# Earlier LayerNorm application and a hand-over between two phases without barrier or reload, in a linear-attention and mixture-of-experts layer

### Which function is being tuned?

```python
# B, N, C = 4, 4096, 1024; 32 heads of 32; 8 experts, hidden size 4096, top 4
x = x + attn(layernorm(x))
x = x + ffn(layernorm(x))

def attn(x):
    q, k, v = split(x @ W_qkv.T)
    q, k = relu(q), relu(k)
    v = concat(v, ones)                    # one more row
    vk = einsum('bhdn,bhne->bhde', v, k)   # over all 4096 tokens
    out = einsum('bhde,bhen->bhdn', vk, q)
    out = out[:, :, :-1] / (out[:, :, -1:] + 1e-15)
    return out @ W_proj.T + b_proj

def ffn(x):
    w = softmax(x @ router_w); w, idx = top_k(w, 4); w = w / w.sum()
    h = gelu(x @ up_w[e])                  # for every expert e
    return sum(w[e] * (h @ down_w[e]) for e in idx)
```

### What was edited?

Four things are edited. The step that applied the first LayerNorm and computed q is cut in two, and the first half (`s1_finish`) is issued before the output projection of the tile before. The two y tiles are kept in SBUF beyond phase B, and phase C reads them in place of y_pair: it begins with the pair of tiles 2 and 3, which are still there, and goes through the pairs back and forth, so that each half expert begins with the resident pair and reloads only the other, as two loads of one tile each. The barrier between B and C gives way to single waits: the up weights (in the buffer w1, which held the q and output projection weights) are loaded after the last output projection, the down weights after the last statistics matmuls of the second LayerNorm. Waits on PSUM banks and on reused buffers in phase C follow the new order of tiles. Debug code that never ran is deleted.

```diff
+        y2 = [Ecm(nc.sbuf_tensor(f"y2_{i}", [128, 4096], BF16)) for i in range(2)]
         with ExitStack() as bctx:
...
-            y2 = [Eb(nc.sbuf_tensor(f"y2_{i}", [128, 4096], BF16)) for i in range(2)]
...
+                EB[("projmm", t)] = st.n
...
-            def s1_apply_qproj(t):
+            def s1_finish(t):
                 tbar("bcast1")
                 EB[("abc1", t)] = ln_bcast(EB[("ab1", t)], ps[3], ps[4],
                                            None, None, half=0)
...
                 bank_r(ps[3], sv, EB[("xln1", t)])
                 bank_r(ps[4], sv, EB[("xln1", t)])
+
+            def s1_qproj(t):
                 tbar("q")
                 nc.tensor.wait_ge(sv.sem, EB[("xln1", t)])
...
                     s2a_attn(i - lg_attn); maybe_bar('s2a_attn')
+                if 0 <= i - lg_s1q < NT:
+                    s1_finish(i - lg_s1q)
                 if 0 <= i - lg_prep < NT:
                     s2b_prep(i - lg_prep); maybe_bar('s2b_prep')
                 if 0 <= i - lg_proj < NT:
                     s2a_proj(i - lg_proj); maybe_bar('s2a_proj')
                 if 0 <= i - lg_s1q < NT:
-                    s1_apply_qproj(i - lg_s1q); maybe_bar('s1_apply_qproj')
+                    s1_qproj(i - lg_s1q); maybe_bar('s1_apply_qproj')
...
-        phase_barrier()
+        ev_b_end = {"st": st.n, "sv": sv.n, "sc": sc.n, "sy": sy.n, "sg": sg.n}
...
-            y_pair = Ec(nc.sbuf_tensor("y_pair", [128, CCH * 1024], BF16))
...
             for s in range(2 * E):
                 if s >= 1:
                     nc.gpsimd.wait_ge(st.sem, ev_up_used[s - 1])
+                else:
+                    nc.gpsimd.wait_ge(st.sem, ev_projmm_last)
...
                 if s >= 1:
                     nc.gpsimd.wait_ge(st.sem, ev_dn_used[s - 1])
+                else:
+                    nc.gpsimd.wait_ge(st.sem, ev_stats2mm_last)
...
                 if s == 0:
                     nc.tensor.wait_ge(sc.sem, ev_gates_done)
-                for tp2 in range(2):
+                    nc.tensor.wait_ge(sv.sem, ev_y_last)
+                    EB_C["resident"] = 1
+                res = EB_C["resident"]
+                firstseg = True
+                for k, tp2 in enumerate([res, 1 - res]):
                     t0, t1 = 2 * tp2, 2 * tp2 + 1
-                    if (s, tp2) == (0, 0):
-                        nc.sync.wait_ge(sy.sem, ev_y_all_st)
-                    nc.sync.wait_ge(st.sem, EB_C.get("ypair_free", 0))
-                    sy.dma(nc.sync,
-                        AP(y_pair, 0, [[CCH * 1024, 128], [1024, CCH], [1, 1024]]),
-                        AP(yscr, tp2 * 1024, [[TOK, 128], [128 * TOK, CCH], [1, 1024]]))
-                    nc.tensor.wait_ge(sy.sem, sy.n)
+                    if k == 1:
+                        if EB_C.get("first_ys", True):
+                            nc.sync.wait_ge(sy.sem, ev_y_all_st)
+                            EB_C["first_ys"] = False
+                        nc.sync.wait_ge(st.sem, EB_C["yfree"])
+                        for j in (t0, t1):
+                            sy.dma(nc.sync,
+                                AP(y2[j % 2], 0, [[4096, 128], [512, CCH], [1, 512]]),
+                                AP(yscr, j * 512, [[TOK, 128], [128 * TOK, CCH], [1, 512]]))
+                        nc.tensor.wait_ge(sy.sem, sy.n)
+                        EB_C["resident"] = 1 - res
...
                     c_up(s, t1)
-                    EB_C["ypair_free"] = st.n
+                    if k == 0:
+                        EB_C["yfree"] = st.n
                     c_down(s, t0)
                     c_down(s, t1)
```

More of the change, by code:

```diff
@@ L501, in s2a_attn @@
                                         EPS_ATTN, None, ALU.add)
[L502 to L530, removed]
                 vguard()
@@ L536, in s2a_attn @@
                 bank_r(ps[0], sv, ev_rn)
[L537 to L550, removed]
                 tbar("attn")
@@ L654, in s1_apply_qproj @@
                                            EB[("abc1", t)])
[L655 to L668, removed]
                 if t + 1 < NT:
@@ L704, in s2b_stats @@
                 EB[("stats2mm", t)] = st.n
[L705 to L720, removed]
             def s2b_finish(t):
@@ L736, in s2b_finish @@
                 EB[("yst", t)] = sy.n
[L737 to L749, removed]
             def s2c_router(t):
@@ L824, in s2c_router @@
                     EB[("gt", t)] = sv.inc(li)
[L825 to L836, removed]
             def s2c_gtp(t):
@@ L893, in build_program @@
             ev_y_all_st = EB[("yst", NT - 1)]
+            ev_projmm_last = EB[("projmm", NT - 1)]
+            ev_stats2mm_last = EB[("stats2mm", NT - 1)]
+            ev_y_last = EB[("y", NT - 1)]
+            ev_router_last = EB[("routermm", NT - 1)]
             dump("gates_fm", gates_fm[:, :], (8, TOK), BF16)
@@ L919, in c_gate @@
                 e = s // 2
-                kprev = (s, t - 2) if t >= 2 else (s - 1, NT - 2 + t)
-                if kprev in ev_gee:
+                kprev = EB_C.get(("gprev", t % 2))
+                EB_C[("gprev", t % 2)] = (s, t)
+                if kprev is not None and kprev in ev_gee:
                     nc.tensor.wait_ge(sc.sem, ev_gee[kprev])
+                bank_w(ps[4 + t % 2])
                 li = nc.tensor.matmul(
@@ L929, in c_gate, with c_up @@
                 nc.scalar.wait_ge(st.sem, ev_g)
-                if (kprev[0], kprev[1], HCH - 1) in ev_gh:
+                if kprev is not None and (kprev[0], kprev[1], HCH - 1) in ev_gh:
                     nc.scalar.wait_ge(sv.sem, ev_gh[(kprev[0], kprev[1], HCH - 1)])
+                if EB_C.get("first_ge", True):
+                    nc.scalar.wait_ge(sv.sem, ev_b_end["sv"])
+                    EB_C["first_ge"] = False
                 li = nc.scalar.copy(ge2[t % 2][:, :], ps[4 + t % 2][:, 0:512])
                 ev_gee[(s, t)] = sc.inc(li)
-            def c_up(s, t):
+                bank_r(ps[4 + t % 2], sc, ev_gee[(s, t)])
+            def c_up(s, t, first=False):
+                ysrc = lambda cc: y2[t % 2][:, cc * 512:(cc + 1) * 512]
                 for hc in range(HCH):
-                    if t == 0 and hc % 4 == 0:
+                    if first and hc % 4 == 0:
                         nc.tensor.wait_ge(sg.sem, EB_C["up_parts"][hc // 4])
                     bk = ps[hc % 2]
+                    bank_w(bk)
                     pv = (s, t, hc - 2) if hc >= 2 else (
@@ L949, in c_up @@
                                   cc * 2048 + (hc + 1) * 128],
-                            y_pair[:, cc * 1024 + (t % 2) * 512:
-                                   cc * 1024 + (t % 2 + 1) * 512],
+                            ysrc(cc),
                             start=(cc == 0), stop=(cc == CCH - 1))
@@ L962, in c_up @@
                         nc.vector.wait_ge(sc.sem, ev_gee[(s, t)])
-                        nc.vector.wait_ge(st.sem, ev_acc.get(
-                            ((s, t - 2) if t >= 2 else (s - 1, NT - 2 + t), "dnmm"), 0))
+                        nc.vector.wait_ge(st.sem, EB_C.get(("ghfree", t % 2), 0))
                     li = nc.vector.tensor_tensor(
@@ L973, in c_down @@
                 for oc in range(CCH):
-                    if t == 0 and oc % 2 == 0:
+                    if EB_C.pop("dn_first_pending", None) == (s,) and False:
+                        pass
+                    if EB_C.get("dn_first") == (s,) and oc % 2 == 0:
                         nc.tensor.wait_ge(sg.sem, EB_C["dn_parts"][oc // 2])
                     bk = ps[2 + oc % 2]
+                    bank_w(bk)
                     pv = (s, t, oc - 2) if oc >= 2 else (
@@ L995, in c_down @@
                     ev_acc[(s, t, oc)] = sv.inc(li)
-                ev_acc[((s, t), "dnmm")] = st.n
+                    bank_r(bk, sv, ev_acc[(s, t, oc)])
+                EB_C[("ghfree", t % 2)] = st.n
                 ev_dn_used[s] = st.n
@@ L1029, in build_program @@
                     nc.tensor.wait_ge(sc.sem, ev_gates_done)
-                for tp2 in range(2):
-                    t0, t1 = 2 * tp2, 2 * tp2 + 1
-                    if (s, tp2) == (0, 0):
-                        nc.sync.wait_ge(sy.sem, ev_y_all_st)
-                    nc.sync.wait_ge(st.sem, EB_C.get("ypair_free", 0))
-                    sy.dma(nc.sync,
-                        AP(y_pair, 0, [[CCH * 1024, 128], [1024, CCH], [1, 1024]]),
-                        AP(yscr, tp2 * 1024, [[TOK, 128], [128 * TOK, CCH], [1, 1024]]))
-                    nc.tensor.wait_ge(sy.sem, sy.n)
+                    nc.tensor.wait_ge(sv.sem, ev_y_last)
[3 more added lines that the diff above has]
+                for k, tp2 in enumerate([res, 1 - res]):
+                    t0, t1 = 2 * tp2, 2 * tp2 + 1
+                    if k == 1:
[9 more added lines that the diff above has]
+                        EB_C["resident"] = 1 - res
+                    if firstseg:
+                        EB_C["dn_first"] = (s,)
                     c_gate(s, t0)
```

(7 more changed lines are left out.)

### What does the profiler show before the change?

One profiled execution on the slowest core, in us unless ns is written; L12 is line 12 of the kernel. 1 busy time (PEld: TensorE's weight loads), 2 busy tenths in 40 slices (PEclk: granted clock), 3 DMA queues, 4 the chain that ended last, 5 costly groups with the idle time before them and its releaser, 6 DMA issues.

```text
span 4502.1 us, 48673 instructions; the slowest of 8 cores (4493.4 to 4502.1 us)
## 1 busy us (share of the span) xinstructions
PE 4095.6 (91%) x18704; PEld 1816.7 (40%) x18704; DVE 1114.4 (25%) x2373; ACT 833.8 (19%) x1398; POOL 146.9 (3%) x153
## 2 busy tenths in 40 slices
PE   5994654299999999999999999999999999999989
PEld 2441211144444444444444444444444444444434
DVE  2333344512222222222222222222222222222212
ACT  1331211111111111111111111111111111111111
POOL 0000000000000000000000000000000000000000
PEclk8997766599999999999999999999999999999999
DMA  5121110153333333333333332323242424242421
GB/s 81 29 47 24 34 40 27 54 85 57 57 57 57 57 57 57 57 57 57 57 56 61 53 64 49 66 47 66 47 70 43 74 39 75 38 75 38 79 72 38
DMA packets 264160, 247.06 MB, mean 55 GB/s; under 512 B 3584, under 2 KB 220800, under 8 KB 263936
## 3 DMA queue, kind: packets, MB, share of 16 engines
q0 software_dynamic: 217552, 155.22, 24.3%
q1 hardware_dynamic: 46384, 88.74, 5.9%
HBM read 386.57 MB, written 12.58 MB: 89 GB/s over the span
## 4 chain that ended last, share of the span: by engine, by line
PE 89%; DVE 5%; DMA 4%; issue 1%; ACT 1%; DVEq 0%; ACTq 0%; SPq 0%; POOLq 0%
PE ps L983 39%; PE ps L946 39%; PE ps L312 5%; PE ps L685 1%; DMA xf32h<-xT 1%; DMA w<-upw 1%; DMA wqkv<-wqkvT 1%; PE ps L154 1%; PE ps L614 1%; DVE qp L563 0%; DMA xbfA<-xT 0%; PE ps L158 0%; PE ps L923 0%; DVE gcmp L784 0%; PE ps L341 0%
## 5 line engine op out<-in xcount | busy, mean ns | idle before, releaser
L946 PE MATMUL ps<-y_pair,w 128*128 128x512 bf16 x8192 | 1785.8, 380 | 7.8 <-DMA w<-upw 7.8
L983 PE MATMUL ps<-gh,dn_bf 128*128 128x512 bf16 x8192 | 1773.3, 379 | 0.0
L946 PEld LDWEIGHTS ps<-y_pair,w 128*128 128x128 bf16 x8192 | 797.6, 98 | 979.5 <-issue 32.3
L983 PEld LDWEIGHTS ps<-gh,dn_bf 128*128 128x128 bf16 x8192 | 801.6, 98 | 966.5
L957 ACT ACTIVATE gt<-ps 128x512 bf16<-128x512 f32 x1024 | 611.5, 597 | 1166.8 <-PE ps L946 1164.5
L965 DVE TENSOR_TENSOR gh<-gt,ge 128x512 bf16<-128x512 bf16 x1024 | 435.2, 425 | 1422.5 <-ACT gt L957 1422.5
L991 DVE TENSOR_TENSOR acc<-acc,ps 128x512 f32<-128x512 f32 x512 | 351.7, 687 | 1401.0 <-PE ps L983 1401.0
L932 ACT CAST ge<-ps 128x512 bf16<-128x512 f32 x64 | 37.3, 584 | 1734.8 <-PE ps L923 1734.8
L312 PE MATMUL ps<-wqkv,xlnA 128*128 128x512 bf16 x1024 | 232.0, 385 | 22.6 <-DMA wqkv<-wqkvT 15.3
L312 PEld LDWEIGHTS ps<-wqkv,xlnA 128*128 128x128 bf16 x1024 | 98.7, 99 | 147.6 <-issue 38.8
L58 POOL DMA_DIRECT2D w<-upw x64 | 55.9, 874 | 2840.3 <-PE ps L946 2035.9
(11 more groups left out here) (86 smaller groups left out, 677.6 us busy)
## 6 DMA issues: line engine op xcount, KB each, us to landing
y_pair<-yscr SPq DMA_DIRECT2D x32, 2048.0 KB, 10.7
w<-upw POOLq DMA_DIRECT2D x64, 1024.0 KB, 8.9
dn_bf<-downw POOLq DMA_DIRECT2D x64, 1024.0 KB, 9.2
xbfA<-xT POOLq DMA_DIRECT2D x8, 1024.0 KB, 10.1
xf32h<-xT SPq DMA_DIRECT2D x16, 512.0 KB, 3.7
outT<-acc SPq DMA_DIRECT2D x4, 2048.0 KB, 6.9
wqkv<-wqkvT POOLq DMA_DIRECT2D x4, 1024.0 KB, 8.9
x_bfB<-xT POOLq DMA_DIRECT2D x4, 1024.0 KB, 9.4
```

Source lines behind the costliest of these rows:

```text
L946: li = nc.tensor.matmul(bk[:, 0:512], up_bf[:, cc * 2048 + hc * 128: cc * 2048 + (hc + 1) * 128], y_pair[:, cc * 1024 + (t % 2) * 512: cc ...
L983: li = nc.tensor.matmul(bk[:, 0:512], dn_bf[:, hc * 1024 + oc * 128: hc * 1024 + (oc + 1) * 128], gh2[t % 2][:, hc * 512:(hc + 1) * 512], ...
```

### How fast was the old version?

| | before |
|---|---|
| time, median of 3 runs | 4505.66 us (4504.01 to 5258.43) |
| the profiled execution's own time | 4503.67 us |
| its span (slowest core) | 4502.1 us |
| PE (matmul) busy | 4095.6 us, 91% |
| VectorE (DVE) busy | 1114.4 us, 25% |
| ScalarE (ACT) busy | 833.8 us, 19% |
| up projection, L946 | 8192 matmuls, 1785.8 us busy |
| down projection, L983 | 8192 matmuls, 1773.3 us busy |
| wait of PE for xlnB before L685 | 61.4 us in 4 waits |
| wait of PE for y_pair before L923 | 30.6 us in 2 waits |

### What was expected?

The prediction took phase B to wait on VectorE chains and phase C to be solid matmuls at full clock. Gains of 44 and 22 less 6 us gave 60 us, so 4445 us, range 4422 to 4472.

### Faster or slower?

Change in run time: -1.4%.

| | before | after |
|---|---|---|
| median of all runs in which both were timed | 4505.33 us | 4471.3 us |
| lowest | 4502.11 us | 4435.24 us |
| ratio, 95% interval | | 0.9861 [0.9843, 0.9879] |
| profiled execution | 4503.67 us | 4436.76 us |
| its span | 4502.1 us | 4435.2 us |

The kernel is 1.4% faster; by the ratio that is 0.0139 x 4505.33 = 63 us.

A forecast was written before the change was run, and what follows sets the result against it.

The forecast's parts named there:

- First term: Phase B: LayerNorm application runs beside the output projection's matmuls, 13 to 16 us for each of three tiles, 44 together.
- Second term: Hand-over to phase C: with y resident and weights loaded early, the second gate matmul runs near 917.3, 22 us earlier.
- Third term: Against: early weight loads collide with last tile's residual loads, 4 us; last y reload becomes two serial loads, 2 us.
- The way to the other side: Residual adds and squares outlast the q projection, weight loads stretch their loads; first term and half the second lost, near 4500 us.
- Nothing in phase C: Phase C from 1022 us on is solid matmuls at clock 1.00; no change expected there.

The follow-up runs named there:

- new hand-over alone: Kernel after with the LayerNorm application put back behind the residual adds, resident y and early weights kept; cores 4 to 7 took 4480.9 to 4487.8 us.

### Why was the prediction right?

The prediction said 4445 us (4422 to 4472) and no difference over 2%. Measured was a ratio of 0.9861 [0.9843, 0.9879], that is 4443 us from 4505.33. Its terms were 44 us gained in phase B, 22 at the hand-over to phase C, and 6 lost to DMA, 60 in sum; in the two profiled executions they are 51.1, 22.3 and 7.8, which is 65.6 of the 66.9 us between the spans (1.3 us are a different start). The mechanism was right; that the forecast lies within 2 us of the measured time is partly luck, since one term was too small by 7 us and the ratio gives 63 us where these two executions give 66.9.

**The main cause.** About three quarters of the gain is in phase B and comes from one move: the next tile's LayerNorm application (9.8 us on VectorE) and its two broadcast matmuls are issued ahead of the current tile's output projection. With that move alone, and barrier and loads as before, the kernel took 0.9883 [0.9841, 0.9926] of the time before; the three intervals from one tile's attention to the next, 309.1 us together before and 258.0 after the full change, took 258.9. The new hand-over alone left them at 308.8. The cause is that PE no longer waits about 17 us for the application before three of the four q projections (16.90, 17.09 and 17.16 us before, nothing after).

**Why the move saves more than it hides.** Before, the q projection waited about 17 us per tile, though the application takes 9.8. The application stood on VectorE behind the residual adds, which wait for a chain of small loads (three of about 3.8 us, each issued only when the adds before it are done). Both the application and that chain are now covered by matmuls. Two runs show that both orders had to change: with only the broadcast moved, the three intervals took 310.4 us, nothing gained; with only VectorE's order changed, they took 296.0 us, since the broadcast waited in PE's queue behind 64 matmuls and the q projection then waited 10.21 us for the application. The Trainium skill, page "PSUM — Partial Sum Buffer", section "Engine vs sequencer instructions", says that VectorE's queue is a strict FIFO and that matmuls start in program order; both traces agree, the application starting at 576.30 us, straight behind the last residual add, although its broadcast was done before the output projection.

**First term, mis-sized: 44 us expected, 51.1 found.** The prediction counted 13 to 16 us for each of three tiles, for the application hidden under the output projection and the residual adds hidden under the q projection. The steps from an attention to the next q projection became shorter by 17.2, 15.8 and 17.2 us, 50.3 together. That is nearly the whole wait of about 17 us each time; what is missing in the second is about 0.8 us for the two broadcast matmuls that now stand ahead, and an output projection that itself took 16.94 us where it took 15.70. Two more effects have no number in that term. The first is the clock. Before, the q projection came after a 17 us pause and took 16.1 to 16.7 us; without the pause it takes 13.98. Windows of the two traces (core 7; from:to, length, busy time and count of PE, PEld, DVE, ACT, POOL, granted clock, DMA share, GB/s); before, the pause, and then the start and the rest of the q projection:

```profile
565.00:582.00 17.00, 0.25 (x1) 0.14 (x2) 12.23 (x20) 0.00 (x0) 0.00 (x0) 0.62 0.09 31
582.00:586.00 4.00, 4.00 (x11) 1.40 (x10) 0.00 (x0) 0.58 (x1) 0.87 (x1) 0.50 0.46 55
586.00:598.00 12.00, 12.00 (x57) 5.31 (x56) 0.00 (x0) 3.66 (x8) 0.00 (x0) 1.00 0.44 70
```

and after, the end of the output projection and the q projection:

```profile
548.00:565.00 17.00, 17.00 (x80) 7.56 (x79) 2.58 (x4) 6.09 (x10) 0.00 (x0) 1.00 0.59 136
```

After the pause the granted clock was 0.50, the lower level of 1.2 GHz, for the first 4 us of the q projection, in which 11 matmuls started; then it was 1.00, the level of 2.4 GHz, with 57 matmuls in 12 us. In the kernel after it is 1.00 all through. The three q projections became shorter by 2.3 + 2.1 + 2.7 = 7.1 us.

The second effect is a loss of 6.3 us behind the q projection (6.0, 0.3 and 0.0). The prediction named the earlier x load that now runs beside the residual loads, but required that the adds and squares still end before the q projection does. In the first interval they don't: the statistics there wait 4.22 us for the squares of x, which VectorE computes straight behind the last add. The adds wait for residual loads, and two of these overlap the x load of tile 2, which the earlier application frees to start at 473.12 us. The chain that ended last, kernel after, core 7:

```profile
473.48 5.28 DMA xf32h<-xT
...
480.28 6.21 DMA xf32h<-xT
...
493.07 2.21 DVE xsqB L473
```

The three residual loads of this tile took 3.76, 3.60 and 3.61 us before, when the x load began only after them, and 6.43, 6.70 and 3.59 us with the earlier application alone. The sum is 50.3 + 7.1 - 6.3 = 51.1. That the two effects nearly cancel is luck; and of the eight cores core 7 gained least in these intervals, the others 53 to 56 us.

**Second term, right: 22 us expected at the hand-over, 22.3 found (20 to 22 over the eight cores).** The prediction let the first up projection start as soon as the gates are ready. From the last gate transpose to the second gate matmul it is 32.7 us in place of 55.0. The first up projection takes 30.57 us, 2.8 more than the second, where 2.6 was expected. What makes it is the early weight load: with the weights loaded only after the gates the interval is 48.6 us, 15.9 of the gain gone. Keeping y in SBUF matters less there: with y loaded again for the first pair, but without the barrier, it is 35.3 us, and core by core 2.7 to 4.1 us more than in the kernel after. These two are not exact shares, for each load hides part of the other's wait, but the order is clear.

**Third term, right in kind: 6 us expected against, 7.8 found.** The prediction had 4 us for early weight loads that slow the last tile's residual loads, and 2 us for the last y reload. The early weight loads collide with the residual loads of the last tile. The chain that ended last, kernel after:

```profile
727.98 3.55 DMA xf32h<-xT
...
733.05 4.89 DMA xf32h<-xT
...
739.46 7.49 DMA xf32h<-xT
```

Before, these took 3.85, 3.87 and 3.56 us. The last part of phase B took 3.9 us more (143.59 against 139.67), and with the weights held back it took 139.64 again. The Trainium skill, page "DMA: Bandwidth & Descriptors", section "Issuing engines are not separate DMA queues", says that loads issued by different engines run on the same 16 DMA engines and interleave; this agrees with these numbers, the small loads being issued by SyncE and the weights by GpSimd. Near the end the last y load still queues behind the output stores and is now two loads in series; the chain that ended last, kernel after:

```profile
4293.75 7.03 DMA outT<-acc
...
4300.85 5.83 DMA y<-yscr
...
4306.75 5.70 DMA y<-yscr
```

PE waits 20.0 us for it where it waited 16.7, 3.3 us more and not 2, and the up projection after that pause takes 30.44 us where it took 29.84. The three parts, 3.9 + 3.3 + 0.6, are the 7.8 us.

**The way to the other side did not come.** It was that the later residual adds and squares would outlast the q projection and that the weight loads would stretch the residual loads far, so that all of the 44 us and half of the 22 would be lost. Both happened in part: the squares outlast the q projection in the first interval, and the weight loads stretch one load to twice its time. Together that is 6.3 + 3.9 = 10.2 us and not 55.

**Nothing in phase C, right.** From 1022 to 4360 us before and from 955 to 4290 us after, PE was busy without a gap at clock 1.00, at 3338 / 15410 = 0.2166 us per matmul record before and 3335 / 15397 = 0.2166 after. The 33.5 MB of y that are no longer loaded changed nothing there, since those loads had been hidden behind the down projection.

### What carries over to other kernels?

When an engine waits for a short piece of work, look at what stands ahead of that work on each queue that it passes: here 9.8 us of VectorE work caused 17 us of wait because adds that depended on DMA stood ahead of it, and moving it on one of the two queues alone brought nothing (PE's) or 13 (VectorE's) of the 51 us. At a phase boundary, replace the barrier by the last reader of each buffer and start the loads of the next phase there; count against it what those loads slow down, which a narrower start, here behind the last residual load, might avoid (not tried). A matmul stage that no longer follows a pause can gain twice, the pause and the slow start.

### What did the runs show of the hardware that was not expected?

- A 512 KB load issued by SyncE took 3.5 to 3.9 us alone, and 7.49 us (9.98 in the run with the new hand-over alone) while a 1 MB weight load that casts from float32 to bf16 was under way. Beside the x load of a tile, 1 MB issued by GpSimd, two such loads took 5.28 and 6.21 us.
- 64 matmuls of 512 columns took 13.98 us when they followed other matmuls directly and 16.1 to 16.7 us after a pause of 17 us; after a pause of 10.21 us they took 15.94 to 16.70, so the shorter pause cost nearly as much. After the 17 us pause the granted clock was 0.50 in the first 4 us and 1.00 from there on.
- Less traffic by 33.5 MB did not change the rate of matmuls that have no wait.
